# Gated cross-attention in split fp32: cross-partition maxima and sums moved from TensorE to VectorE, context cut at key tiles, first loads and splits rearranged, all engine orders renewed

### What is the reference?

```python
# x (4,256,512), ctx (4,1601,512); 32 heads, 8 key/value groups, head width 128, all fp32
q = layernorm(x) @ Wq + bq                    # (b, 256, 8 groups, 4 heads, 128)
k, v = split(ctx @ Wkv + bkv)                 # (b, 1601, 8 groups, 128) each
attn = softmax(q . k / sqrt(128))             # over the 1601 keys
x = x + tanh(g_xattn) * ((attn @ v) @ Wo + bo)
# then a small layer: base linear 512 -> 512 plus a top-2 of 8 low-rank experts
x = x + tanh(g_ffn) * ffn(layernorm(x))
```

### Which lines change?

Four things: (1) maximum and sum cross the partitions on VectorE for every group but the sum of the last: a 32x32-block transpose of the 128x512 tile in SBUF, a reduction to 128x16, two exchanges of partition halves and quarters by small copies with a 128x16 operation after each, and a second block transpose that spreads the result (into PSUM for the maximum, into SBUF for the inverse sum). ScalarE's copy of the inverse falls away, and the running sum begins with tile 0 + tile 1 instead of a copy. (2) The context is stored and loaded chunk after chunk, 384, 384, 384 and 450 columns in place of 402, 402, 402 and 396, so no key tile lies across two chunks. (3) The first loads come in the order Wk, chunk 0, biases, Wv, chunk 1, x, Wq, chunks 2 and 3; the first Wv is split by ScalarE and VectorE in place of GpSimd, the first Wq by ScalarE and GpSimd in place of ScalarE and VectorE. (4) The orders of all four compute engines are new; two groups now form one period.

```diff
-CW = 402
-CHUNKS = [(c * CW, min(CW, KEYS_E - c * CW), min(CW, KEYS - c * CW)) for c in range(NCH)]
+CT = 3
+STARTS = [c * CT * P for c in range(NCH)] + [KEYS_E]
+CHUNKS = [(STARTS[c], STARTS[c + 1] - STARTS[c], min(STARTS[c + 1], KEYS) - STARTS[c]) for c in range(NCH)]
+CTX_LOADS = 2
...
         sp.dma_start(wk_raw[:, :, :], Wk[0]).then_inc(wk_ld, 16)
-        for c in range(NCH):
-            for i in range(CTX_PARTS[c]):
+        for i in range(CTX_LOADS):
+            load_ctx(0, i)
+        sp.dma_start(biases[:, :], biases_d).then_inc(bias_ld, 16)
+        sp.dma_start(wv_raw[:, :, :], Wv[0]).then_inc(wv_ld, 16)
+        for i in range(CTX_LOADS):
+            load_ctx(1, i)
+        sp.dma_start(xin[:, :], x).then_inc(x_ld, 16)
+        sp.dma_start(wq_raw[:, :, :], Wq[0]).then_inc(wq_ld, 16)
+        for c in range(2, NCH):
+            for i in range(CTX_LOADS):
                 load_ctx(c, i)
...
     def _(dve):
-        def row_max(g):
-            dve.wait_ge(mt_mm, g + 1)
-            dve.tensor_reduce(mrow[:, :], bank(B_M).rearrange("p (h n) -> p h n", h=GQ), AX.X, ALU.max)\
-               .then_inc(mr_s, 1)
+        def max_flip(g):
+            dve.wait_ge(mx_s, (KT - 1) * (g + 1))
+            fold_step(dve.transpose(flip[:, :], rmax[:, :]))
+
+        def sum_flip(g):
+            dve.wait_ge(sm_s, (KT - 1) * (g + 1))
+            fold_step(dve.transpose(flip[:, :], csum[:, :]))
+
+        def quadrant(op):
+            folded()
+            fold_step(dve.tensor_reduce(quad[:, :], flip[:, :].rearrange("p (b j) -> p b j", j=BLK), AX.X, op))
+
+        def halves(op):
+            folded()
+            dve.tensor_copy(swap[0:64, :], quad[64:128, :])
+            fold_step(dve.tensor_copy(swap[64:128, :], quad[0:64, :]))
+            folded()
+            fold_step(dve.tensor_tensor(pairs2[:, :], quad[:, :], swap[:, :], op))
+
+        def quarters(op):
+            folded()
+            for at, of in ((0, 32), (32, 0), (64, 96)):
+                dve.tensor_copy(swap[at:at + 32, :], pairs2[of:of + 32, :])
+            fold_step(dve.tensor_copy(swap[96:128, :], pairs2[64:96, :]))
+            folded()
+            fold_step(dve.tensor_tensor(full[:, :], pairs2[:, :], swap[:, :], op))
+
+        def max_spread(g):
+            folded()
+            dve.transpose(bank(B_M).rearrange("p (b j) -> p b j", j=BLK),
+                          full[:, :].unsqueeze(2).to_broadcast([P, NB, BLK])).then_inc(mb_s, 1)
+
+        def inverse(g):
+            folded()
+            fold_step(dve.reciprocal(full[:, :], full[:, :]))
+
+        def inverse_spread(g):
+            folded()
+            dve.transpose(rrow[:, :].rearrange("p (b j) -> p b j", j=BLK),
+                          full[:, :].unsqueeze(2).to_broadcast([P, NB, BLK])).then_inc(inv_s, 1)
...
             dve.wait_ge(ex_s, len(STEPS) * g + step_of(kt) + 1)
-            if kt == 0:
+            so_far = sT[:, 0, :]
+            if kt == 1:
...
-                dve.tensor_copy(sum_bank(g), sT[:, 0, :]).then_inc(sm_s, 1)
-                return
-            dve.wait_ge(sm_s, KT * g + kt)
-            if kt == KT - 1:
-                need(dve, rs_mm, g)
-            dve.tensor_tensor(sum_bank(g) if kt < KT - 1 else csum[:, :], sum_bank(g), sT[:, kt, :], ALU.add)\
+            else:
+                dve.wait_ge(sm_s, (KT - 1) * g + kt - 1)
+                so_far = sum_bank(g)
+            dve.tensor_tensor(sum_bank(g) if kt < KT - 1 else csum[:, :], so_far, sT[:, kt, :], ALU.add)\
...
         for i in range(0, 4):
-            first_wq_lo(i)
-        ctx_lo(*CTX_UNITS[6])
-        for u in range(0, 2):
+            ctx_lo(0, i)
+        for k in range(0, 2):
+            first_wv_lo(k)
+        for i in range(0, 2):
+            ctx_lo(1, i)
+        v_lo(0, 0)
         x_stats()
-        ctx_lo(*CTX_UNITS[2])
         x_mean_var()
-        ctx_lo(*CTX_UNITS[3])
...
     def _(pe):
-        keep_warm(32)
-        keys_part(0, 0, 0)
-        keys_part(0, 0, 1)
-        keep_warm(44)
-        keys_part(0, 0, 2)
-        keys_part(0, 0, 3)
-        for kt in range(0, 2):
+        keep_warm(48)
+        keys(0, 0)
+        for kt in range(0, 3):
             value_tile(0, kt)
+        keys(0, 1)
+        value_tile(0, 3)
         x_transposes()
-        keys(0, 1)
-        for kt in range(2, 4):
+        for kt in range(4, 6):
             value_tile(0, kt)
         query(0)
...
-        def max_transposes(g):
-            pe.wait_ge(mx_s, (KT - 1) * (g + 1))
-            need(pe, sub_s, len(STEPS) * g)
-            transposes([(bank(B_M)[:, h * TOK:(h + 1) * TOK], rmax[:, h * TOK:(h + 1) * TOK])
-                        for h in range(GQ)], mt_mm)
-
-        def max_spread(g):
-            pe.wait_ge(mr_s, g + 1)
-            transposes([(bank(B_M)[:, h * TOK:(h + 1) * TOK], mrow[:, h:h + 1].to_broadcast([P, P]))
-                        for h in range(GQ)], mb_mm)
```

More of the change, by code:

```diff
@@ L328, in _ @@
                   allow_small_or_imprecise_dtypes=True).then_inc(iota_rdy, 1)
-        for part in (ctx[0][:, :, KEYS:KEYS_E], ctx[1][:, :, KEYS:KEYS_E],
+        tail = CHUNKS[-1][2]
+        for part in (ctx_chunk(ctx[0], NCH - 1)[:, :, tail:], ctx_chunk(ctx[1], NCH - 1)[:, :, tail:],
                      kh[0][:, KEYS:KEYS_E], kh[1][:, KEYS:KEYS_E]):
@@ L538, in _ @@
         tanh_gates()
[L539 to L549, removed]
+        for u in range(1, 3):
+            v_hi(0, u)
+        for c in range(2, 4):
+            k_hi(0, c)
+        for kt in range(0, 13):
             evict(0, kt)
         v_hi(0, 3)
+        k_hi(1, 0)
@@ L553, in _ @@
+        q_copy(1)
+        k_hi(1, 1)
+        for b in range(0, 2):
+            exp(0, b)
+        q_hi(1)
+        k_hi(1, 2)
+        p_hi(0, 0)
+        exp(0, 2)
+        evict(1, 0)
+        p_hi(0, 1)
+        exp(0, 3)
+        k_hi(1, 3)
+        for kt in range(2, 4):
+            p_hi(0, kt)
+        evict(1, 1)
+        p_hi(0, 4)
+        v_hi(0, 4)
+        evict(1, 2)
+        for b in range(4, 7):
+            exp(0, b)
+        p_hi(0, 5)
         for g in range(KVH - 2):
             if g % 2 == 0:
+                pass
+            else:
+                evict(g, 3)
+                v_hi((g + 1) // 2 - 1, 5)
+                p_hi(g - 1, 6)
+                evict(g, 4)
+                exp(g - 1, 7)
+                for kt in range(7, 9):
+                    p_hi(g - 1, kt)
+                evict(g, 5)
+                v_hi((g + 1) // 2 - 1, 6)
+                for kt in range(9, 11):
+                    p_hi(g - 1, kt)
+                for kt in range(6, 8):
+                    evict(g, kt)
+                for kt in range(11, 13):
+                    p_hi(g - 1, kt)
+                for kt in range(8, 13):
+                    evict(g, kt)
+                o_hi(g - 1)
+                for c in range(0, 2):
+                    k_hi(g + 1, c)
@@ L566, in _ @@
                     p_hi(g, kt)
-                exp(g, 3)
-                for kt in range(0, 2):
+                for kt in range(0, 3):
                     evict(g + 1, kt)
@@ L661, in _ @@
[L661 to L665, removed]
+                o_hi(g)
+                for u in range(2, 4):
+                    v_hi((g + 1) // 2, u)
+                for b in range(0, 3):
+                    exp(g + 1, b)
+                for c in range(0, 2):
+                    k_hi(g + 2, c)
+                for kt in range(0, 4):
+                    p_hi(g + 1, kt)
+                exp(g + 1, 3)
@@ L666, in _ @@
+                q_copy(g + 2)
+                for b in range(4, 6):
+                    exp(g + 1, b)
+                k_hi(g + 2, 2)
+                q_hi(g + 2)
+                k_hi(g + 2, 3)
+                p_hi(g + 1, 4)
+                v_hi((g + 1) // 2, 4)
+                for kt in range(0, 3):
+                    evict(g + 2, kt)
+                exp(g + 1, 6)
+                p_hi(g + 1, 5)
+        g = KVH - 2
+        evict(g + 1, 3)
+        p_hi(g, 6)
         exp(g, 7)
         v_hi((g + 1) // 2, 5)
+        p_hi(g, 7)
@@ L668, in _ @@
+        v_hi((g + 1) // 2, 6)
+        p_hi(g, 8)
         evict(g + 1, 4)
-        for kt in range(8, 10):
-            p_hi(g, kt)
+        p_hi(g, 9)
         for kt in range(5, 7):
@@ L699, in _ @@
         exp(g + 1, 6)
-        p_hi(g + 1, 10)
+        for kt in range(10, 12):
+            p_hi(g + 1, kt)
+        o_hi(g)
         exp(g + 1, 7)
-        for kt in range(11, 13):
-            p_hi(g + 1, kt)
+        p_hi(g + 1, 12)
         inverse_rows(g + 1)
@@ L878, in _ @@
-        for kt in range(1, 4):
+        for c in range(2, 4):
+            k_lo(0, c)
+        for kt in range(1, 13):
             running_max(0, kt)
-        k_lo(0, 3)
-        for kt in range(4, 9):
-            running_max(0, kt)
-        v_lo(0, 2)
-        for kt in range(9, 13):
-            running_max(0, kt)
-        v_lo(0, 3)
+        max_flip(0)
+        max_quadrant(0)
+        v_lo(0, 3)
```

(255 more changed lines are left out.)

576 lines of the change are left out of this document (192 added, 384 removed).

### What does the profiler show before the change?

One profiled execution on the slowest core, in us unless ns is written; L12 is line 12 of the kernel. 1 busy time (PEld: TensorE's weight loads), 2 busy tenths in 40 slices (PEclk: granted clock), 3 DMA queues, 4 the chain that ended last, 5 costly groups with the idle time before them and its releaser, 6 DMA issues.

```text
span 396.2 us, 7418 instructions; the slowest of 8 cores (391.6 to 396.2 us)
## 1 busy us (share of the span) xinstructions
PE 380.0 (96%) x2145; PEld 330.6 (83%) x2145; DVE 287.3 (73%) x427; ACT 227.7 (57%) x384; POOL 269.2 (68%) x206
## 2 busy tenths in 40 slices
PE   7898999999999999999999999999999999989985
PEld 7897889977998889878998889878998889867772
DVE  1578669975697559975797559974897489989553
ACT  3264448853686428853686429852786348959400
POOL 3405616978299947978299957978389959669910
PEclk9999899999999999999999999999999999999999
DMA  7952020012400060012300061013300020250000
GB/s 187 300 199 101 28 108 19 10 55 74 153 12 2 1 213 10 19 53 90 136 18 0 0 214 28 1 55 115 124 2 1 2 106 3 77 218 2 0 2 26
DMA packets 7719, 27.38 MB, mean 69 GB/s; under 512 B 1152, under 2 KB 3200, under 8 KB 5504
## 3 DMA queue, kind: packets, MB, share of 16 engines
q1 hardware_dynamic: 7680, 26.92, 20.4%
HBM read 26.65 MB, written 0.26 MB: 68 GB/s over the span
## 4 chain that ended last, share of the span: by engine, by line
PE 80%; DVE 7%; issue 5%; ACT 3%; DMA 2%; POOL 1%; SPq 1%; DVEq 0%; ACTq 0%; POOLq 0%
PE psum L1096 26%; PE psum L1097 25%; PE psum L1098 25%; PE psum L1145 4%; DMA x_in<-in_x 2%; DVE running_max L762 1%; DVE ctx_lo L722 1%; DVE acc L821 1%; ACT scoresT L477 1%; POOL pT_lo L360 1%; DVE oT_lo L808 1%; ACT ctx_hi L439 1%; ACT pT_hi L508 1%; DVE psum L804 1%; DVE psum L790 0%
## 5 line engine op out<-in xcount | busy, mean ns | idle before, releaser
L360 POOL TENSOR_TENSOR pT_lo<-scoresT,pT_hi 128x512 fp32r<-128x512 f32 (+1 forms) x104 | 132.4, 1300 | 61.0 <-ACT pT_hi L508 60.6
L477 ACT ACTIVATE scoresT<-psum 128x512 f32<-128x512 f32 (+1 forms) x104 | 59.2, 594 | 37.8 <-PE psum L1098 31.9
L762 DVE TENSOR_TENSOR running_max<-psum,running_max 128x512 f32<-128x512 f32 (+1 forms) x88 | 60.5, 688 | 18.0 <-ACT scoresT L477 14.0
L508 ACT ACTIVATE pT_hi<-scoresT 128x512 fp32r<-128x512 f32 (+1 forms) x104 | 62.9, 628 | 17.9 <-PE psum L1098 15.8
L774 DVE TENSOR_TENSOR scoresT<-scoresT,psum 128x1024 f32<-128x1024 f32 (+1 forms) x64 | 63.7, 1012 | 7.2 <-PE psum L1145 7.2
L492 ACT ACTIVATE scoresT<-scoresT 128x1024 f32<-128x1024 f32 (+1 forms) x64 | 57.1, 895 | 16.2 <-DVE scoresT L774 16.0
L790 DVE TENSOR_TENSOR psum<-psum,scoresT 128x512 f32<-128x512 f32 x88 | 61.0, 694 | 3.5
L1096 PE MATMUL psum<-wv_hi,ctx_lo 128*128 128x256 f32 (+1 forms) x208 | 58.2, 280 | 0.0
L1097 PE MATMUL psum<-wv_lo,ctx_hi 128*128 128x256 f32 (+1 forms) x208 | 58.0, 279 | 0.0
L1098 PE MATMUL psum<-wv_hi,ctx_hi 128*128 128x256 f32 (+1 forms) x208 | 58.0, 279 | 0.0
L1096 PE MATMUL psum<-ctx_hi,wk_lo 128*128 128x402 f32 (+1 forms) x128 | 46.3, 362 | 3.9 <-DVE ctx_lo L722 3.9
(11 more groups left out here) (133 smaller groups left out, 716.0 us busy)
## 6 DMA issues: line engine op xcount, KB each, us to landing
wq_raw<-in_Wq SPq DMA_DIRECT2D x8, 1024.0 KB, 5.8
wo_raw<-in_Wo SPq DMA_DIRECT2D x7, 1024.0 KB, 5.9
wk_raw<-in_Wk SPq DMA_DIRECT2D x8, 256.0 KB, 2.6
wv_raw<-in_Wv SPq DMA_DIRECT2D x4, 512.0 KB, 3.7
ctx_raw<-in_ctxT SPq DMA_DIRECT2D x4, 402.0 KB, 11.0
last_wo_raw<-in_Wo SPq DMA_DIRECT2D x1, 1024.0 KB, 6.1
WbT<-in_WbT SPq DMA_DIRECT2D x1, 1024.0 KB, 8.5
ctx_raw<-in_ctxT SPq DMA_DIRECT2D x4, 201.0 KB, 5.3
```

What stands on the lines that cost most here:

```text
L360: pool.tensor_tensor(lo[0:n, :], sT[0:n, kt, :], f32(hi[0:n, :]), ALU.subtract)\
L477: act.activation(sT[0:n, kt, :], bank(kt % S_RING)[0:n, :], ACT.Copy).then_inc(s_ev, 1)
L508: act.activation(p_slot(g, kt)[0][0:n, :], sT[0:n, kt, :], ACT.Copy).then_inc(p_hi_s, 1)
L762: dve.tensor_tensor(rmax[0:n, :], bank(kt % S_RING)[0:n, :], so_far, ALU.max).then_inc(mx_s, 1)
```

### What were the times without the change?

| | before |
|---|---|
| time, median of 3 runs | 414.83 us (414.51 to 415.95) |
| profiled execution: span of the slowest core | 396.2 us (cores 391.6 to 396.2) |
| busy: PE / DVE / POOL / ACT | 380.0 (96%) / 287.3 (73%) / 269.2 (68%) / 227.7 (57%) us |
| chain that ended last | PE 80%, DVE 7%, issue 5%, ACT 3%, DMA 2% |
| from 100 to 140 us: PE / DVE / ACT / POOL busy | 39.61 / 29.82 / 26.06 / 31.06 us of 40 |
| from 40 to 60 us: mean granted TensorE clock | 0.92 (1.00 in the stretches around it) |
| keep-warm transposes before the first half of the first keys, and in the middle of it | 5.60 and 4.96 us |

### Faster or slower?

New time over old: 1.0643, so slower.

| | before | after |
|---|---|---|
| first chip, median | 414.83 us (413.08 to 418.81, 5 runs) | 449.9 us (440.25 to 462.78, 5 runs); the two that count for the ratio 440.25 and 440.91 |
| ratio there | | 1.0643, 95% interval 1.0542 to 1.0744 |
| second chip, median | 397.64 us | 440.54 us (439.68 to 441.05, 4 runs) |
| ratio there | | 1.1076, 95% interval 1.1053 to 1.1099 |
| span of the profiled execution | 396.2 us | 438.7 us (cores 435.8 to 438.7) |

A forecast was written before the change was run, and what follows sets the result against it. TensorE was taken to set the pace between the first 42 us and the last 50. Transposes, start, mid-kernel stalls and tail: 414.8 - 13.5 - 6 + 3 + 3 = 401.3 us, given as 401.5, range 392 to 411.

The forecast's parts named there:

- 120 small operations of 0.15 us, and 3 us for stalls in mid-kernel: Folds on VectorE: eight to nine small operations each, about 0.15 us apiece; waits behind GpSimd instructions add 3 us in mid-kernel.
- VectorE reaches 325 us, 85% busy, and keeps up: VectorE, whole kernel: folds add some 3.5 us each, 7 a group, less 2.2 that go; 325 us or 85% busy.
- The folds take TensorE's transposes off it, 13.5 us: TensorE, all groups: 30 batches of transposes go, 0.45 us saved for each, 13.5 us in all.
- The start gains 6 us: Kernel start: value and key work from about 12 us, late-key wait and lower-clock spell gone; 6 us saved.
- The tail pays 3 us: Tail: last maximum takes 3.5 us or more, not about 2.3, before 13 serial GpSimd low parts; 3 us added.
- The strongest way to slower: Every group: folds wait on GpSimd, maximum 4 to 5 us late, VectorE sets pace; about 420 us; slower given 0.13.

### Why was the prediction wrong?

The prediction was 401.5 us, 3% faster than 414.83; the kernel took 1.064 times the time of before on the first chip and 1.108 times on a second one (440.5 against 397.6 us). It started from 414.8 us while its terms were read from an execution with a span of 396.2 us; taken as a difference, it said 13 us less, and the kernel took 43 us more.

**The main cause.** A fold is the way of a maximum or a sum across the partitions on VectorE. Of 15 folds, each has six copies of 16 columns from SBUF to SBUF and two combining steps that read two SBUF tiles. Beside a running GpSimd instruction such an operation ends only when that instruction ends: a 32x16 copy that takes 0.17 us when GpSimd is idle took 2.34 us beside a 2.39 us subtraction, and both ended within 0.02 us of each other; all 50 small operations that lasted over 0.23 us ended within 0.04 us of the end of a GpSimd instruction. With only the exchanged rows moved to PSUM, same instructions, same order, the 120 small operations fell from 72.2 to 20.9 us, VectorE's busy time from 370.7 to 321.7 us, and the kernel from 440.5 to 387.2 us, 0.976 of before. So the contention in the small operations cost 53 us, and without it the change is a gain of 2.4%. The new orders, chunks and first loads with the old transposes took 397.7 us, the same as before (1.0011); the folds alone in the old orders took 456.6 us (1.152).

The Trainium skill states this in "SBUF — State Buffer", section "Who interferes with whom": VectorE and GpSimd share a pair of SBUF ports as an exclusive lock held for the whole instruction, taken by copies in a two-port mode and, against GpSimd's reads, by a tensor_tensor with two SBUF inputs, while an operation with at most one SBUF input outside these modes and tensor_reduce stay clear. By that page 8 of the 12 operations of a sum's fold can meet the lock, the six copies and the two combining steps. The trace agrees on each kind: copies and combining steps stretched, the reduction at 681 ns and the operations with an operand in PSUM did not, and the first running sum, which now reads two SBUF tiles and writes PSUM, took 1093 ns against 694 for the ones that read PSUM.

**"120 small operations of 0.15 us, and 3 us for stalls in mid-kernel": this step failed.** The size without contention was near (0.17 us). The mechanism was known and named, from one operation at 12.78 us that took 2.36 us in place of 0.54, but it was charged once, 3 us for the whole mid-kernel, and not for each instruction. In the kernel before GpSimd is busy 68% of the span, mostly with operations of 1.0 to 2.4 us, and each small operation asks anew: four copies in a row paid 4.65 us. An estimate from the trace of before: GpSimd busy for 0.68 of the span, half of that in operations of 1.3 us and half in ones of 1.0 and 2.4 us, so that a random moment inside one has about 0.8 us left to go; 120 x 0.68 x 0.8 = 65 us. The small operations took 51.3 us more than with the rows in PSUM, 0.43 us each.

**"VectorE reaches 325 us, 85% busy, and keeps up": failed with it.** It was busy 370.7 us, 34 to 38 of every 40 us in mid-kernel. With the contention away it is busy 321.7 us, near the forecast, and TensorE waits for it about 6 us in all, against 10 before. But even then it is busy 37.5 of 40 us from 60 to 140 us, so the average of 83% hides how little reserve there is.

**"The folds take TensorE's transposes off it, 13.5 us": right in kind, too large.** The kernel with the rows in PSUM and the one with the transposes put back differ in the folds alone: TensorE is busy 367.1 against 376.1 us, 9.0 less, and the kernel takes 387.2 against 397.7 us, 10.5 less. The 380.0 us of before hold 28 keep-warm transposes more besides. In the kernel as changed this does not show, since its 1997 instructions are busy 382.8 us, 15.7 more than the same 1997 without contention: gaps in which TensorE stood still for VectorE were followed by stretches at the lower clock. Behind one gap of 4.34 us the granted clock was 0.50 (1.2 GHz) for 4 us, and the mean over the kernel was 0.953 to 0.961 in place of 0.994 to 0.999. So the 53 us are about 16 us of slower matmuls and, for the rest, waits of TensorE: 19.4 us for the low part of the output, 12.6 for that of the probabilities, 10.1 for the running maximum, against 1.0, 5.6 and 0.7 us.

**"The start gains 6 us": the start did, the time did not.** The new loads and splits with the old transposes put back reached the transposes of the first maximum at 47.6 us against 54.6. In that kernel TensorE gave it back, with 7.5 us of waits at the transposes against 1.2 before, and it took the time of before. The 10.5 us that the whole change gains without contention are the folds' alone. How much of the start's gain another order would keep was not tried.

**"The tail pays 3 us": near without contention, too small with it.** From the first step of the last maximum's way across the partitions to GpSimd's first low part it took 5.0 us before, 7.3 us with the rows in PSUM and 10.2 us in the kernel as changed; there GpSimd's 13 low parts, still 1.3 us each, then lay spread over 22.3 us in place of 16.6 as well.

**The strongest way to slower, as forecast, had the right resource and the wrong fold.** It put the loss, and 420 us, down to a late maximum (its own 24 us on top of 401.3 make 425). In mid-kernel a fold of the maximum takes 5.1 to 7.0 us, since it falls where GpSimd often rests; the folds of the sum take 13.4 to 14.3 us, since GpSimd splits weights then, against 7.0 to 8.7 us without contention, and their small operations hold about 52 of the 72.2 us. But neither alone is the cause: sums repaired alone gave 430.2 us, maxima repaired alone 434.7 us, both 387.2 us. With the sums repaired the maxima moved into GpSimd's splits, and their small operations went from 19.9 to 46.8 us.

### What carries over to other kernels?

Before work is moved to VectorE in a kernel whose GpSimd is busy, list each new operation by where its operands lie, and charge every SBUF-to-SBUF copy and every operation with two SBUF inputs the rest of a GpSimd instruction times the share of time that GpSimd is busy, whatever its own size; 16 columns paid as much as 402 did. One operand moved to PSUM made the same fold three and a half times cheaper in its small steps and turned a loss of 11% into a gain of 2.4%. When such a cost is repaired in part, look at the trace again, since the operations that are left meet GpSimd at other moments.

### What did the runs show of the hardware?

- A 32x32-block transpose of 128x512 fp32 on VectorE takes 0.70 us from SBUF to SBUF and 0.72 us from a broadcast 128x16 tile into PSUM, and never more than 0.73 us (30 instances, 670 to 728 ns). Of the 22 that go from SBUF to SBUF 18 began beside a running GpSimd instruction, 8 of them with more than 0.9 us of it to go, and none took longer than 0.715 us, so they did not pay as the copies did.
- GpSimd did not pay in turn for operations this short: its low part of the probabilities takes 1315 ns beside the contended folds, 1314 ns with the rows in PSUM, and 1300 ns in the kernel before.
- The wait goes to the end of the GpSimd instruction whatever the size: a copy of 32x16 elements took 2.34 us beside a GpSimd subtraction, a two-input operation of 128x402 elements 2.36 us in the kernel before.
